# Narrow attentions: head rows spread by products instead of transfers, and dummy products on TensorE

## The chip, the cores and the metric

The kernel runs on one Trainium2 chip, on all eight cores. Each core works on one sequence of 512 tokens with 128 features, and no core waits for another. The metric is the device time in microseconds (us) of the slowest core. The program is written by hand engine by engine, with semaphores: TensorE (PE, matrix products; PEld its weight loads), VectorE (DVE), ScalarE (ACT), GpSimd (POOL) and SyncE (SP, which here only issues transfers).

## The reference

Eight layers in a row, each added to x after a layer norm. Cut to what matters:

```python
x = x + patched_attn(ln(x))    # 16 heads of 8 features, each block of 128 tokens for itself
x = x + product_key_ffn(ln(x)) # ffn0
x = x + wide_attn(ln(x))       # 16 heads of 64 features
x = x + product_key_ffn(ln(x)) # ffn1, the same weights
x = x + attn_a(ln(x))          # attn1: 16 heads of 8 features over all 512 tokens
x = x + linear_ffn(ln(x))      # lin0: two linear maps without activation
x = x + attn_b(ln(x))          # attn2: as attn1, fused qkv weights
x = x + linear_ffn(ln(x))      # lin1, the same weights

def attention(x, Wq, bq, Wk, bk, Wv, bv, Wo, bo):   # patched, attn_a and attn_b, per head h
    q, k, v = x @ Wq + bq, x @ Wk + bk, x @ Wv + bv
    w = softmax(q[h] @ k[h].T / sqrt(8))
    return concat(w @ v[h]) @ Wo + bo
```

## The kernel before

The stages follow each other with a barrier between them (`Scope.clear`, L50). `narrow_attention` is used three times: as *patch* (`local=True`), *attn1* and *attn2*. x stays in SBUF as four tiles of 128 tokens.

**Start of a stage.** VectorE takes the statistics (L584 to L589), GpSimd the inverse root (L595), VectorE normalises (L600, four instructions). TensorE transposes the four tiles (L435), ScalarE copies them to SBUF as `xnT` (L308). TensorE makes q (L439), k (L440) and v (L443). A product of float32 operands of 512 columns stands in the trace as two records.

**The stacks.** q and k are each split into a rounded part a (ScalarE, L313) and the rest b (VectorE, L358), both float32r, so that one product over a, a, b against a, b, a has nearly full precision. For this `stackQ` and `stackK` of [128, 16 heads, 512] hold, for each head, 8 dimensions times three copies in rows 0 to 23, zeros, and in row 127 the row of maxima (against a row of minus ones). To write them SyncE issues six transfers of 256 KB (L258, `stack`), each from a [128, 512] tile to 8 partitions, and one for the minus ones (L143). The zeros come from memsets: of patch on GpSimd, VectorE and ScalarE at the start, of attn1 and attn2 on GpSimd in ffn1. TensorE waits for all six at the head of the loop (`rows_in`).

**The loop.** For each head, q times k goes to PSUM for the maxima (L466, patch L464), VectorE reduces (L378, L374), TensorE transposes the maxima (L473), VectorE casts them (L386) and SyncE writes them to row 127 of `stackQ` (L271). Then TensorE makes k times q with that row, so that the maxima are taken off (L489, patch L486), ScalarE takes exponentials (L321), TensorE weighs the values for groups of four heads in four column strips (L508, patch L505). The group's result is copied (L329), transposed (L517) and normalised (L392, L395). Scores for maxima run LEAD heads ahead: 3 in attn, 8 in patch, where the maxima of four heads go together and one product with the identity (L450) follows each head of the lead. There are three PSUM banks for maxima and three for exponentials. All engines work in program order.

**Meanwhile.** In patch the fold of the product-key weights (L668 to L684), in attn1 that of the linear weights (L1071 to L1094) runs after v, as `meanwhile`.

## Time and profile before

| | before |
|---|---|
| median of 3 runs | 609.21 us (605.1 to 610.11) |
| span of the profiled execution, its slowest core | 604.0 us (the eight cores: 598.4 to 604.0) |
| PE busy | 425.1 us, 70% |
| DVE busy | 311.5 us, 52% |
| ACT busy | 251.6 us, 42% |
| POOL busy | 156.6 us, 26% |
| stage starts on VectorE: ffn0, wide, ffn1, attn1, lin0, attn2, lin1 | 105.8, 165.4, 313.3, 374.7, 480.2, 489.0, 593.0 us |

### The profile page before, as it was taken

Reading aid. Unit: us, or ns where it says so; the run is one execution under the profiler, and the core shown is the slowest. Engines: PE = TensorE matmul, PEld = TensorE weight load, DVE = VectorE, ACT = ScalarE, POOL = GpSimd, SP = SyncE. Lnnn points to the kernel's source line nnn. Section 1 sums busy time; section 2 is a strip of 40 time slices with the busy share of each in tenths; the row PEclk is TensorE's granted clock in tenths of the full one; section 3 lists DMA queues with packets and bytes.
Section 4 is the critical chain, followed back from the end, with each engine's and each line's share of the span. In section 5 each row is a group of like instructions: output and inputs, shape, how many; then the busy total and the mean of one; then the engine's idle time right before and its main releaser. Section 6 shows DMA issues by size and latency. Waiting matters only on the chain. (4 is left out here: it accounts for less than half of the span.)

```text
span 604.0 us, 6224 instructions; the slowest of 8 cores (598.4 to 604.0 us)
## 1 busy us (share of the span) xinstructions
PE 425.1 (70%) x2132; PEld 259.0 (43%) x2132; DVE 311.5 (52%) x703; ACT 251.6 (42%) x453; POOL 156.6 (26%) x120
## 2 busy tenths in 40 slices
PE   0406987757857899999957687506999560199983
PEld 0306864327834455556533287303454240044522
DVE  7103411699468666665237993205984230098812
ACT  3200232375246777774404670100867120057650
POOL 9600000652030655555516656000000020000001
PEclk9855556679959999999988689755999755599996
DMA  3751000600000000000013000251000005300000
GB/s 87 122 70 16 1 2 0 141 1 2 0 0 1 0 2 0 2 1 2 0 40 27 1 1 1 37 56 14 2 1 2 2 1 63 41 1 2 1 1 17
DMA packets 18878, 11.48 MB, mean 19 GB/s; under 512 B 11024, under 2 KB 15888, under 8 KB 18848
## 3 DMA queue, kind: packets, MB, share of 16 engines
q1 hardware_dynamic: 18176, 9.58, 10.6%
q0 software_dynamic: 672, 1.51, 1.3%
q8 instruction: 17, 0.28, 0.2%
q14 instruction: 13, 0.11, 0.1%
HBM read 5.91 MB, written 0.26 MB: 10 GB/s over the span
## 5 line engine op out<-in xcount | busy, mean ns | idle before, releaser
L378 DVE TENSOR_REDUCE attn_rowmax<-banks 128x1 f32<-128x512 f32 x128 | 80.3, 674 | 61.3 <-PE banks L466 61.3
L321 ACT ACTIVATE attn_probs<-banks 128x512 f32<-128x512 f32 x128 | 70.2, 599 | 93.3 <-PE banks L489 93.0
L466 PE MATMUL banks<-attn_stackK,attn_stackQ 127*128 127x512 f32 x128 | 62.0, 510 | 54.0 <-DMA attn_stackK<-attn_k_b 53.1
L466 PEld LDWEIGHTS banks<-attn_stackK,attn_stackQ 127*128 127x128 f32 x128 | 26.4, 208 | 86.5 <-DMA attn_stackK<-attn_k_b 28.4
L1426 DVE TENSOR_REDUCE wide_rowmax<-banks 128x1 f32<-128x512 f32 x64 | 43.9, 691 | 31.9 <-PE banks L1526 31.5
L592 POOL MEMSET lin_power<- 128x4 f32 x2 | 0.2, 101 | 199.3 <-POOLq L50 199.3
L489 PE MATMUL banks<-attn_stackQ,attn_stackK 128*128 128x512 f32 x128 | 50.7, 411 | 1.1 <-ACT attn_probs L321 0.9
L1359 ACT ACTIVATE wide_probs<-banks 128x512 f32<-128x512 f32 x64 | 36.8, 596 | 31.3 <-PE banks L1555 29.1
L464 PE MATMUL banks<-patch_stackK,patch_stackQ 127*128 127x128 f32 x64 | 17.5, 424 | 27.2 <-DMA patch_stackK<-patch_k_b 27.2
L1305 POOL TENSOR_TENSOR wide_part_sums<-wide_probs 128x512 f32<-128x512 f32 x15 | 19.1, 1274 | 66.4 <-ACT wide_probs L1359 66.4
L321 ACT ACTIVATE patch_probs<-banks 128x512 f32<-128x512 f32 x16 | 9.6, 597 | 61.0 <-PE banks L486 61.0
L1569 PE MATMUL banks<-wide_probs,wide_v 128*64 128x512 f32 x128 | 34.3, 616 | 0.0
L374 DVE TENSOR_REDUCE patch_rowmax<-banks 128x4 f32<-128x512 f32 x16 | 11.1, 692 | 43.0 <-PE banks L464 43.0
L508 PE MATMUL banks<-attn_probs,attn_v_one 128*32 128x512 f32 x256 | 32.9, 602 | 0.0
L995 PE MATMUL banks<-ffn_diag,ffn_gate 128*128 128x128 f32 x256 | 30.1, 276 | 2.3 <-DVE ffn_gate L920 2.3
L794 POOL TENSOR_TENSOR ffn_pair<-ffn_sim 128x2048 f32<-128x2048 f32 x8 | 30.1, 3774 | 5.3 <-ACT ffn_sim L823 5.3
L995 PEld LDWEIGHTS banks<-ffn_diag,ffn_gate 128*128 128x128 f32 x256 | 29.5, 192 | 4.1 <-DVE ffn_gate L920 2.6
L1526 PE MATMUL banks<-wide_k_aa,wide_q_ab 128*128 128x512 f32 x64 | 27.0, 430 | 4.0 <-ACT wide_k_aa L1344 1.5
L912 DVE SCALAR_TENSOR_TENSOR ffn_gate<-ffn_pair,ffn_best,ffn_gate 128x512 f32<-128x512 f32 x32 | 29.3, 972 | 0.0
L489 PEld LDWEIGHTS banks<-attn_stackQ,attn_stackK 128*128 128x128 f32 x128 | 24.1, 192 | 10.5 <-issue 5.0
L464 PEld LDWEIGHTS banks<-patch_stackK,patch_stackQ 127*128 127x128 f32 x64 | 15.4, 330 | 28.5 <-issue 28.5
L1554 PE MATMUL banks<-wide_q_ab,wide_k_aa 128*128 128x512 f32 x64 | 26.3, 411 | 0.5 <-ACT wide_probs L1359 0.5
(252 smaller groups left out, 838.3 us busy)
## 6 DMA issues: line engine op xcount, KB each, us to landing
attn_stackQ<-attn_q_a SPq DMA_DIRECT2D x4, 256.0 KB
attn_stackK<-attn_k_a SPq DMA_DIRECT2D x4, 256.0 KB
patch_stackQ<-patch_q_a SPq DMA_DIRECT2D x2, 256.0 KB
patch_stackK<-patch_k_a SPq DMA_DIRECT2D x2, 256.0 KB
wide_w_q_whole<-in_L_attn_b_kernel_dram SPq DMA_DIRECT2D x1, 512.0 KB, 5.3
wide_w_k_whole<-in_L_attn_b_kernel_dram SPq DMA_DIRECT2D x1, 512.0 KB, 7.1
wide_w_wv<-in_L_attn_b_kernel_dram SPq DMA_DIRECT2D x1, 512.0 KB, 7.2
wide_w_wo<-in_L_attn_b_WO_dram SPq DMA_DIRECT2D x2, 256.0 KB, 5.9
```

The source lines that it names most:

```text
L321: act.activation(probs[:, head % SLOTS, SEQ * unit:SEQ * (unit + 1)], ps_exp[(UNITS * head + unit) % 3], ACT.Exp, scale=D ** -0.5).then_in ...
L378: dve.tensor_reduce(rowmax[:, slot, col + u:col + u + 1], ps_max[(UNITS * head + u) % 3], AX.X, ALU.max).then_inc(max_done, 1)
L464: last = pe.matmul(bank[:, tile(t)], q[:, tile(t)], k[:, tile(t)], start=True, stop=True)
L466: last = pe.matmul(bank[:], q[:, tile(u)], k, start=True, stop=True)
L489: last = pe.matmul(bank, stackK[:, head, tile(u)], stackQ[:, head, :], start=True, stop=True)
L508: last = pe.matmul(pv_banks[group][32 * j:32 * (j + 1), :], lhs, probs[:, head % SLOTS, SEQ * kt:SEQ * (kt + 1)], start=(kt == 0), stop=(k ...
L794: pool.tensor_tensor(pair[:, n], sim[:, n, 0, :, 0:ROWS].unsqueeze(3) .to_broadcast([P, PK_HEADS, ROWS, KEYS]), sim[:, n, 1].unsqueeze(2). ...
L912: dve.scalar_tensor_tensor(gate[:, b, h, :], pair[:, n, h].rearrange("p a k -> p (a k)"), best[:, n, h, TOP - 1:TOP], gate[:, b, h, :], AL ...
L995: last = pe.matmul(ps_gate[b][:, P * c:P * (c + 1)], gate[:, b, h, P * c:P * (c + 1)], diag[:, b, h, :], start=(h == 0), stop=(h == PK_HEA ...
L1359: act.activation(probs[:, pair % 2, h, SEQ * kt:SEQ * (kt + 1)], ps_exp[j % 2], ACT.Exp, scale=SCALE)\
L1426: dve.tensor_reduce(rowmax[:, pair % 2, unit:unit + 1], ps_max[unit % 2], AX.X, ALU.max)\
L1569: last = pe.matmul(ps_pv[D * j:D * (j + 1), :], v[:, kt, D * head:D * (head + 1)], probs[:, pair % 2, j, SEQ * kt:SEQ * (kt + 1)], start=( ...
```

## The change

`NarrowBuffers` with its stacks goes, and `Spread` comes: a constant matrix of zeros and ones. With it TensorE copies the 8 dimensions of each of four heads to rows 0 to 23 of a strip of 32 rows: for each group of four heads two products of 512 columns (part a, then part b added) for q and two for k. ScalarE copies the result from PSUM (VectorE the first q). Row 24 of each strip takes the maxima; in `k_rows` the bias of the copy sets it to -1.

- In patch a product takes the 32 rows of its head. A step is two heads, and each fourth of a tile is scored for both heads of maxima and exponentials in turn (`score_pairs`), in four different strips.
- In attn1 and attn2 a product takes 64 rows, which hold two heads. `q_rows` exists twice there, with the other head's rows set to zero by a mask as the scale of the copy. The heads go in the order 0, 2, 1, 3 of a group, so that scores for maxima (three steps ahead) and for exponentials lie in different halves of the rows.
- The row of maxima is transposed, cast and sent in each step, also in patch.
- The bias of v is multiplied by Wo on TensorE and added to x with bo; v has no bias of its own.
- xnT is copied in two halves, and q is projected in two halves.
- The folds of weights move: product-key to the start of ffn0, linear to the start of lin0.
- Dummy products of the identity, 512 columns each (`keep_clock_up`): two ahead of the first transposes of patch, attn1, attn2, ffn1, wide and lin1, one behind the k projection of patch, attn1 and attn2.
- Gone are the memsets of the stacks, those of `zero` and `minus_one`, and the product with the identity in patch's lead. That of `v_one` runs once, in patch, behind the inverse root.

```diff
-            def stack(n, part, done, rows):
-                sp.wait_ge(done, 1)
-                for row in rows:
-                    tile = stackQ if n == "q" else stackK
-                    sp.dma_start(tile[D * row:D * (row + 1), :, :].bitcast(F32),
-                                 part[:].bitcast(F32)).then_inc(rows_in, 16)
-
-            sp.wait_ge(buffers.stack_zero, 2 * HEADS)
...
+            for step in range(STEPS):
+                heads = heads_at(step)
+                group, first = heads[0] // GROUP, 32 * (heads[0] % GROUP) + MAX_ROW
+                rows = q_rows[first:first + 32 * (len(heads) - 1) + 1:32, group, kind_of(heads[0]), :]
+                sp.wait_ge(misc_free, misc.index(f"max{step}") + 1)
+                sp.dma_start(rows.bitcast(F32), maxT[:, step % 2, :].bitcast(F32)).then_inc(maxrow_in[step % 2], 16)
...
+            copy("k", 0)
+            if not local:
+                act.wait_ge(first_q_done, 1)
+                copy("q", 0)
+            act.wait_ge(spread.v_zero, 2)
+            for n, group in spreads[2:7]:
+                copy(n, group)
...
+                    if step < 2 and half:
+                        copy("kq"[step], 3)
...
+            keep_clock_up(pe, ps_max[0], ident, 2)
...
+            pe.matmul(ps_proj["k"], wk, xnT[:], start=True, stop=True).then_inc(proj_full["k"], 1)
+            keep_clock_up(pe, ps_max[0], ident, 1)
+
+            def spread_group(n, group):
+
+                rows = slice(32 * group, 32 * (group + 1))
+                for part, done in ((part_a, a_done), (part_b, b_done)):
+                    index = 0 if part is part_a else 1
+                    pe.wait_ge(done[n], 1)
+                    last = pe.matmul(ps_spread[n, group], spread.of(n, index)[rows, :], part[n][rows, :],
+                                     start=(index == 0), stop=(index == 1))
+                last.then_inc(spread_full, 1)
...
+            spread_group("k", 0)
+            spread_group("q", 0)
+            pe.wait_ge(bias_ready, 1)
...
+            spread_group("k", 1)
+            spread_group("q", 1)
...
+            def operands(step, unit):
+                head = heads_at(step)[unit if local else 0]
+                j = head % GROUP
+                rows = slice(32 * j, 32 * (j + 1)) if local else slice(64 * (j // 2), 64 * (j // 2 + 1))
+                return q_rows[rows, head // GROUP, kind_of(head), :], k_rows[rows, head // GROUP, :]
...
+            for step in range(STEPS):
+                max_step = step + LEAD if step + LEAD < STEPS else None
+                kts = range(step % PER_GROUP * TURNS, (step % PER_GROUP + 1) * TURNS)
+                if local:
+                    score_pairs(max_step, step)
+                else:
+                    score_units(max_step, step, (0, 1))
+                if step + AHEAD < STEPS:
+                    max_transpose(step + AHEAD)
+                if not local:
+                    score_units(max_step, step, (2, 3))
+                if out_group_at(step) is not None:
+                    group_transpose(out_group_at(step))
+                if step >= PER_GROUP:
+                    for kt in kts:
+                        weigh_values(step // PER_GROUP - 1, kt)
+                if step < 2:
+                    pe.wait_ge(copy_done, copied(*("q", 2) if step == 0 else ("k", 3)))
+                    spread_group("kq"[step], 3)
...
+def keep_clock_up(pe, bank, ident, products):
+
+
+    for n in range(products):
+        pe.matmul(bank, ident[:], ident[:].unsqueeze(1).to_broadcast([P, TILES, P]), start=True, stop=True)
```

## Rows read from the trace of the kernel before

**Rows 1.** the page's groups: line, engine, operation, count, busy, mean ns, idle before.
```profile
L321 ACT ACTIVATE attn_probs<-banks 128x512 f32<-128x512 f32 x128 | 70.2, 599 | 93.3 <-PE banks L489 93.0
```

**Rows 2.** the waits of the kernel: engine, line, what it waited for, us, times, longest.
```profile
PE banks L466 <- DMA attn_stackK<-attn_k_b: 53.1, 2, 28.2
...
PE banks L464 <- DMA patch_stackK<-patch_k_b: 27.2, 1, 27.2
```

**Rows 3.** windows of two attention loops: us, busy of each engine, granted clock, DMA share.
```profile
61.00:84.00 23.00, 21.95 (x131) 18.32 (x130) 7.08 (x14) 6.46 (x11) 0.00 (x0) 0.50 0.01 2
...
414.00:478.00 64.00, 60.90 (x298) 29.57 (x297) 43.96 (x88) 37.41 (x69) 0.00 (x0) 0.93 0.00 1
```

**Rows 4.** timeline of the patch stage's start: start us, us, engine, line, operation.
```profile
6.25 5.28 POOL L132 MEMSET patch_stackQ<- 128x6144 f32 x1
...
6.46 7.82 DVE L600 TENSOR_SCALAR patch_xn<-x,patch_mean_var,patch_rstd 128x128 f32<-128x128 f32 x4
...
50.28 1.09 PE L464 MATMUL banks<-patch_stackK,patch_stackQ 127*128 127x128 f32 x4 [27.20 <-DMA patch_stackK<-patch_k_b]
```

**Rows 5.** timeline of the patch loop and of its last instruction.
```profile
61.51 1.05 PE L486 MATMUL banks<-patch_stackQ,patch_stackK 128*128 128x128 f32 x4
...
84.21 0.66 PE L505 MATMUL banks<-patch_probs,patch_v_one 128*32 128x128 f32 x8
...
93.54 1.12 PE L486 MATMUL banks<-patch_stackQ,patch_stackK 128*128 128x128 f32 x4
...
103.72 0.69 DVE L415 TENSOR_TENSOR x<-x,banks 128x512 f32<-128x512 f32 x1 [3.51 <-PE banks L557]
```

**Rows 6.** the transfers out of patch_maxT, landing time.
```profile
DMA to landing us min/median/max: 1.7/1.7/1.8
```

**Rows 7.** timeline of attn1 from its first instruction to its first maxima.
```profile
374.69 0.87 DVE L584 BATCH_NORM_STATS2 attn_stats<-x 128x6 f32<-128x128 f32 x4 [0.94 <-PEq L50]
...
377.26 1.11 DVE L600 TENSOR_SCALAR attn_xn<-x,attn_mean_var,attn_rstd 128x128 f32<-128x128 f32 x4 [1.20 <-POOL attn_rstd L595]
...
379.68 2.05 PE L439 MATMUL banks<-attn_xnT,attn_w 128*128 128x512 f32 x2 [0.78 <-ACT attn_xnT L308]
...
384.19 0.75 DVE L358 SCALAR_TENSOR_TENSOR attn_k_b<-banks,attn_w_bk,attn_k_a 128x512 fp32r<-128x512 f32 x1 [0.81 <-ACT attn_k_a L313]
...
412.93 3.54 PE L466 MATMUL banks<-attn_stackK,attn_stackQ 127*128 127x512 f32 x6 [24.86 <-DMA attn_stackK<-attn_k_b]
...
413.73 3.68 DVE L378 TENSOR_REDUCE attn_rowmax<-banks 128x1 f32<-128x512 f32 x6 [25.26 <-PE banks L466]
```

**Rows 8.** timeline of the attn1 loop.
```profile
417.32 0.27 DVE L386 CAST attn_maxT<-banks 4x128 fp32r<-4x128 f32 x1
...
449.71 1.07 PE L508 MATMUL banks<-attn_probs,attn_v_one 128*32 128x512 f32 x8
...
450.71 0.50 PE L466 MATMUL banks<-attn_stackK,attn_stackQ 127*128 127x512 f32 x1
...
461.94 0.28 DVE L386 CAST attn_maxT<-banks 4x128 fp32r<-4x128 f32 x1 [1.16 <-PE banks L473]
```

**Rows 9.** windows of one and two us: the clock as attn1 and attn2 begin.
```profile
377.00:378.00 1.00, 0.34 (x2) 0.27 (x2) 0.74 (x3) 0.00 (x0) 0.22 (x1) 0.83 0.00 0
...
532.00:534.00 2.00, 1.62 (x5) 0.71 (x6) 2.00 (x5) 0.00 (x0) 0.00 (x0) 1.00 0.00 1
```

**Rows 10.** timeline of attn2, first instruction of its VectorE and first scores.
```profile
488.97 0.87 DVE L584 BATCH_NORM_STATS2 attn_stats<-x 128x6 f32<-128x128 f32 x4 [1.12 <-PEq L50]
...
526.58 3.57 PE L466 MATMUL banks<-attn_stackK,attn_stackQ 127*128 127x512 f32 x6 [28.21 <-DMA attn_stackK<-attn_k_b]
```

**Rows 11.** timeline of the end: eight records in attn2 and eight in the last stage.
```profile
590.22 1.16 PE L557 MATMUL banks<-attn_w,attn_outT_all 128*128 128x128 f32 x8 [0.69 <-ACT attn_outT_all L340]
...
597.92 2.07 PE L1159 MATMUL banks<-lin_w_folded,lin_xnT 128*128 128x128 f32 x8 [0.69 <-ACT lin_xnT L1137]
```

**Rows 12.** timeline of the second product-key stage's start.
```profile
315.89 2.83 DVE L600 TENSOR_SCALAR ffn_xn<-x,ffn_mean_var,ffn_rstd 128x128 f32<-128x128 f32 x4 [1.20 <-POOL ffn_rstd L595]
```

More of the change, by code:

```diff
@@ L361, in _ @@
[L361 to L368 removed]
+            dve.wait_ge(bias_full, 1)
@@ new lines, in _ @@
+                if t % 2:
+                    last.then_inc(xnT_full, 1)
+            if out_major:
+                pe.wait_ge(w_ready, 1)
+            else:
+                pe.wait_ge(weights.qk_loaded, 16 * weights.QK_LOADS)
+            for half in range(2):
+                pe.wait_ge(xnT_done, half + 1)
+                columns = slice(2 * P * half, 2 * P * (half + 1))
+                last = pe.matmul(ps_proj["q"][:, columns], wq, xnT[:, columns], start=True, stop=True)
+            last.then_inc(proj_full["q"], 1)
```

549 lines of the change are left out of this document (302 added, 247 removed).

## The prediction

> **What bounds the kernel now.** I read the waits of the kernel first, because 604.0 us of span hold only 425 us of TensorE and 312 of VectorE: something neither engine does must set the time. Two waits stand out: TensorE sat 53.1 us in two pieces for the transfer that writes attn_k_b into the stack, and 27.2 us in one for the same transfer of the patch stage [rows 2]. The reader should see the size: 80 us, 13% of the span, in three places where all five engines are still. Next come the windows, which show what each loop lives on. In the patch loop TensorE is busy 21.95 of 23 us at a granted clock of 0.50, its lower level of 1.2 GHz; VectorE has 7.08 and ScalarE 6.46. In the attn1 loop TensorE has 60.90 of 64 at 0.93, and VectorE 43.96 [rows 3]. So three waits for transfers, one loop bound by TensorE at half clock, and two loops that TensorE and VectorE share. Last I read the timelines of each stage's start and end, for the pieces of the sum.
>
> **Before each loop: the stacks give way to products.** Six transfers of 256 KB and the row of minus ones go; in their place each group of four heads costs two products of 512 columns for q and two for k, and copies on ScalarE.
>
> *attn1.* VectorE starts the stage at 374.69, has xn by 378.37 and the last half of k at 384.94; the first scores run at 412.93 [rows 7]. The clock fell during the wait for xn: 0.83 in the microsecond after 377 [rows 9]. Two dummy products there are each what a q projection is, 2.05 us with its latency at the lower level [rows 7]; at the higher one they take about 1.7 together and end before xn is ready, so they cost nothing and hold the clock. Without that cover (clock already low) they take 3.4 us and push the first transpose by 1.2. At full clock q and k projections fall from about 3.7 to 1.9 us and the halved copy of xnT gives 0.4: k's second half at about 382.2. Behind it lie the second product of k (0.2), q (0.4), V in eight records (1.1, as the eight of 1.16 [rows 11]), and k and q of group 1 (0.9): first scores at 385.0. ScalarE needs 0.6 us a copy [rows 1], three of them in this stretch, under TensorE's work. Gain 27.9 us; at half clock it is 25.
>
> *attn2.* From 488.97 to 526.58 it takes 37.6 us [rows 10]; by the same working 10.4. Gain 27.2.
>
> *patch.* Here a second thing is late. GpSimd's memset of 5.28 us and the four normalisations overlap, and those take 7.82 us [rows 4] against 1.11 in attn1 [rows 7]: VectorE stands while GpSimd fills. The large memsets go; that of v_one stays right behind rstd. The nearest row is the second product-key stage, where the same memset stretches the four to 2.83 [rows 12]. So xn is ready at 6.46 + 2.83 = 9.3 instead of 14.3. From xn to the last half of k it is 6.6 us in attn1 [rows 7], less 0.8 for halves: 15.1. Then 3.5 to 4 us for the products as above, between the two clock levels: first scores at 18.5, where they were at 50.28 [rows 4]. Gain 31.8, bounds 30 and 33. The dummies wait only for the identity, far ahead of xn, and cost nothing.
>
> **The loops.** *Three leading steps of patch.* 50.28 to 61.51 is 11.2 us [rows 4, 5]. Now six heads instead of eight go ahead, without a dummy each, and VectorE paces them: two reductions of about 0.65 and a cast of 0.3 a step, 5.3 us with two spread products. Gain 5.9.
>
> *Patch loop.* Sixteen heads from 61.51 to 94.66 are 33.2 us, 4.15 for two [rows 5]. A new step has two heads: sixteen products of 128 columns, a transpose, two groups of values of 0.6 us each [rows 5], half a group transpose. If the products lie in different rows of the array and run together, they take 0.9 to 1.7 instead of 3.4 us, and the step 2.5 to 3.3. The new wait is the row of maxima, sent each step instead of every four heads: transpose 0.4, cast 0.3, landing 1.7 [rows 6], some 3 us with VectorE's turn; behind it stand the next exponential's scores, and ScalarE waits for those. One whole step and the values lie between, so it is just covered; in the first two steps, without values, it sets the pace at about 2.8. I take 25 us for eight steps, 3.1 each. Gain 8.0. Bounds: 20 us (VectorE and the row of maxima pace it) and 33 (no overlap).
>
> Whether products in different rows overlap, the trace doesn't show. In columns it does: eight records of 512 columns, two for each of four heads, need 1.07 us [rows 8], where one after another at 2.4 GHz they would need 3.4. I take the overlap in rows by that nearest row. The Trainium skill, page "TensorE: Matmul & The Clock Gate", section "Part 3: Packing small matmuls", says the same of rows: products in different groups of 32 rows start about 4 ns apart. By it the sixteen would take a quarter and the loop nearer 22 us than 25.
>
> *attn loops.* VectorE reduces six tiles in 3.68 us, a pitch of 0.60 [rows 7]. Four and the cast are 2.6 us a step, with a normalisation in four steps 2.7. The casts of the first and last head lie 44.6 us apart, 2.97 a step [rows 8]: 0.25 is TensorE's. With scores of two heads in different halves of the rows, TensorE needs 0.9 + 1.0 + 0.3 = 2.2 us a step and VectorE sets it. I take 2.5 of the possible 3.7 us back. Against it stand ScalarE's three copies in the first two steps: 1.9 us, with a slack of 0.2 to 0.5 a step, since an exponential is 0.6 [rows 1]; VectorE is held up through the scores in TensorE's queue. I charge 1.0. Gain 1.5 in each; bounds -2 and +3.
>
> **The other stages.** The fold of the product-key weights moves from patch, where a wait hid it, into ffn0. Its transposes lie ahead of xn; its products and a copy of 0.6 us lie behind: +1.8 us, less about 1.1 as the clock rises earlier. I take +0.7 (0 to +2). In ffn1 v_one's memset is gone: the normalisations take 1.11 instead of 2.83 [rows 7, 12], 1.7 us, and a first projection at full clock gives 1.5 more: 3.2. The linear fold moves into lin0, ahead of xn, about 2.8 us of work in a wait of 3; eight records then take 1.16 instead of 2.07 [rows 11]. Gain 1.0 (-1.5 if the clock is low). lin1 has dummies instead: 1.3. In wide xn is late by other work and the dummies change nothing: 0.
>
> **Sum.** 31.8 + 5.9 + 8.0 - 0.7 + 3.2 + 27.9 + 1.5 + 1.0 + 27.2 + 1.5 + 1.3 = 108.6. The profiled span of 604.0 becomes 495.4. The median of the runs, 609.2, lies 5.2 above that span: 500.6, so 500 us.
>
> **The rivals.**
>
> *No overlap in rows (B).* The products then take as long as 128 rows do. Against it speak the columns [rows 8]. Price: patch loop +8, its leading steps +3, attn loops +2.5 each: 517 us.
>
> *Half clock in both attn loops (C).* Products of 64 rows may not hold the clock. For it: the patch loop stayed at 0.50 with TensorE busy 95% [rows 3]. Against: as VectorE paced the 127-row products at the start of attn2, the clock was full [rows 9]. Price: scores 1.7, values 1.9, transpose 0.4 make a step 4.0 instead of 2.8: 12 steps are 14 us, with start and end 18 for each stage: 536 us.
>
> *Changes of shape cost (D).* A value group takes 1.00 us to the next scores [rows 8], while two times 512 columns at 2.4 GHz are 0.85: 0.15 for a change there and back. The new step adds one more around the transpose of maxima: 40 steps at 0.15 to 0.2, 6 to 8 us where nothing covers it: 507 us. The Trainium skill, page "TensorEngine Tiling (Array Packing)", section "Key Properties", says that a change of tiling mode drains the engine; the 0.15 us agree.
>
> *All loops at VectorE's pace (E).* The patch steps take 2.4 us and the attn ones 2.65: 490 us.
>
> *Slower (F).* The score products of 32 or 64 rows run at the pace of a full-precision product, 0.85 us for 512 columns instead of 0.21. An attn step is then 8 x 0.85 + 1.3 = 8.1 us against 2.97: 164 us in 32 steps and some 30 in patch: about 690 us. From 0.6 us a product on it eats the gain. Against it: stacks of 127 rows run in 0.40 to 0.50 us with latency [rows 8], and nothing ties that to 128.
>
> *The wait stays (G)* is a size only: the weights fetched ahead now move when the first rows of maxima do, worth up to 5 us, inside the range.
>
> **How the numbers follow.** My forecast A has 0.50, B 0.14, C 0.12, D 0.09, E 0.12, F 0.03. The range 486 to 524 reaches from E with its bounds past B and leaves out C and F, 0.15. All but F are faster by over 1%, about what a measurement here can tell from no change: faster 0.97, same 0, slower 0.03.
>
> **What would show it.** Right: no wait of over 5 us for a transfer; first scores near 18.5 us, and 10 to 11 us into attn1 and attn2; casts 2.7 to 2.8 us apart in attn and 3 apart in patch; clock 1.00 through the attn loops; four products of patch within the time of one or two. Wrong: a clock of 0.50 in attn with steps of 4 us (C), products of one step in single file (B), gaps around the transposes (D), scores longer than 0.6 us (F), or ScalarE's copies ahead of the first exponentials holding TensorE.

## The result, and the profile after

The changed kernel took 509.2 us in the median of its four runs (501.7 to 527.0) against 607.6 for the kernel before on the same chip (median of four runs, three of which give the 609.2 above). At times part of the cores of a chip were granted a lower clock than the rest, which lengthened the wide attention by 12 us and more: the ratio of the two kernels, 0.828 with an interval of 0.823 to 0.833, is that of runs without it, and stages are compared below on cores without it, except in experiments 5, 6 and 12 and in the trace of experiment 9, where every core had it. The forecast of 500 with its range of 486 to 524 holds the time. The profiled execution has a span of 499.6 us (495.5 to 499.6 over the cores), where 495.4 was forecast.

The page of the kernel after: spans, busy times, clock and two groups, the one that answers to [rows 1] and the reductions that VectorE paces the loops with.

```profile
span 499.6 us, 6475 instructions; the slowest of 8 cores (495.5 to 499.6 us)
...
PE 420.1 (84%) x2210; PEld 236.8 (47%) x2210; DVE 304.5 (61%) x710; ACT 264.6 (53%) x490; POOL 131.8 (26%) x111
...
PEclk9855697999799999999998979995999859559998
...
L385 DVE TENSOR_REDUCE attn_rowmax<-banks 128x1 f32<-128x512 f32 x128 | 81.3, 680 | 13.4 <-PE banks L515 12.9
L330 ACT ACTIVATE attn_probs<-banks 128x512 f32<-128x512 f32 x128 | 67.8, 601 | 23.8 <-PE banks L522 23.5
```

TensorE is busy for nearly as long as before (420 us after 425), but of 500 instead of 604: what went is standing still. ScalarE's wait ahead of the exponentials fell from 93.3 [rows 1] to 23.8 us. The three waits for the stacks [rows 2] are gone; the one wait of TensorE for a transfer that is left in a narrow attention is this one of the list of waits:

```profile
PE banks L514 <- DMA patch_q_rows<-patch_maxT: 4.2, 1, 4.2
```

By stages, each from VectorE's first statistics to the next stage's (patch from the start of the span), as the median over the eight cores in us:

| stage | before | after | gained | forecast |
|---|---|---|---|---|
| patch | 106.5 | 58.3 | 48.1 | 45.7 |
| ffn0 | 57.9 | 58.1 | -0.2 | -0.7 |
| wide | 147.5 | 147.5 | 0 | 0 |
| ffn1 | 59.7 | 56.8 | 2.9 | 3.2 |
| attn1 | 104.7 | 79.1 | 25.7 | 29.4 |
| lin0 | 8.8 | 8.6 | 0.2 | 1.0 |
| attn2 | 104.0 | 79.1 | 24.9 | 28.7 |
| lin1 | 10.9 | 9.9 | 1.1 | 1.3 |

patch gave 2.4 us more than forecast, the two attentions 3.7 and 3.8 us less. The experiments look for what the attentions lack, and for what each part of the change is worth.

Timeline of the kernel after, core 2, from the start of attn1 to its first scores, then its first and last cast of maxima; it answers to [rows 7, 8].

```profile
321.63 0.87 DVE L673 BATCH_NORM_STATS2 attn_stats<-x 128x6 f32<-128x128 f32 x4 [0.95 <-PEq L50]
322.24 1.88 PE L650 MATMUL banks<-ident 128*128 128x512 f32 x4
324.19 1.11 DVE L689 TENSOR_SCALAR attn_xn<-x,attn_mean_var,attn_rstd 128x128 f32<-128x128 f32 x4 [1.20 <-POOL attn_rstd L684]
324.59 1.09 PE L442 MATMUL banks<-ident,attn_xn 128*128 128x128 f32 x4 [0.47 <-DVE attn_xn L689]
...
327.55 1.02 PE L650 MATMUL banks<-ident 128*128 128x512 f32 x2
...
332.39 0.96 PE L515 MATMUL banks<-attn_k_rows,attn_q_rows 64*128 64x512 f32 x3
...
336.73 0.27 DVE L392 CAST attn_maxT<-banks 4x128 fp32r<-4x128 f32 x1
```

The two dummies end at 324.1, ahead of xn, and the first scores run 10.8 us into the stage, where they ran at 38.2. The last cast starts at 381.52, so the loop between the first and the last takes 44.8 us; it was 44.6 [rows 8]. Windows of the same core (us, busy of PE, PEld, DVE, ACT, POOL, granted clock): the lead, the first steps, the steps with values.

```profile
330.00:334.00 4.00, 3.59 (x18) 2.29 (x16) 1.83 (x3) 3.50 (x6) 0.77 (x1) 1.00 0.00 0
336.00:350.00 14.00, 14.00 (x38) 5.95 (x37) 10.99 (x22) 7.75 (x14) 0.00 (x0) 0.50 0.01 2
352.00:382.00 30.00, 28.77 (x173) 10.41 (x171) 27.84 (x56) 22.73 (x44) 0.00 (x0) 1.00 0.01 2
```

Ahead of the loop the clock of this core is full, as the dummies should have it. It falls 2.6 us behind the first scores, to 1.2 GHz, for 17 us, and is full again once the values run. In twelve of the sixteen attention stages (two on each of eight cores) it fell 2.0 to 4.7 us behind the first scores; in the other four, attn1 of cores 1, 3, 6 and 7, it was down as they began or 0.2 us later. In all sixteen it stayed down for 17 to 27 us. The granted clock also has a reading of 0.81 in some of the windows below, which is a level of its own and no mix of the other two.

### The profile page after: what moved, and what is told of

Read it like the earlier page. It is cut to its first block and busy times, and to the rows that moved or that the text cites. A ratio compares the mean times of both kernels' runs of the same rounds, so it can differ in the third digit from the quotient of the medians.

```text
span 499.6 us, 6475 instructions; the slowest of 8 cores (495.5 to 499.6 us)
## 1 busy us (share of the span) xinstructions
PE 420.1 (84%) x2210; PEld 236.8 (47%) x2210; DVE 304.5 (61%) x710; ACT 264.6 (53%) x490; POOL 131.8 (26%) x111
## 5 line engine op out<-in xcount | busy, mean ns | idle before, releaser
L385 DVE TENSOR_REDUCE attn_rowmax<-banks 128x1 f32<-128x512 f32 x128 | 81.3, 680 | 13.4 <-PE banks L515 12.9
L330 ACT ACTIVATE attn_probs<-banks 128x512 f32<-128x512 f32 x128 | 67.8, 601 | 23.8 <-PE banks L522 23.5
L515 PE MATMUL banks<-attn_k_rows,attn_q_rows 64*128 64x512 f32 x128 | 61.6, 563 | 1.1 <-DVE attn_rowmax L385 1.0
L522 PE MATMUL banks<-attn_q_rows,attn_k_rows 64*128 64x512 f32 x128 | 58.5, 533 | 0.9 <-ACT attn_probs L330 0.9
L515 PEld LDWEIGHTS banks<-attn_k_rows,attn_q_rows 64*128 64x128 f32 x128 | 25.7, 229 | 34.0 <-issue 22.7
L1411 POOL TENSOR_TENSOR wide_part_sums<-wide_probs 128x512 f32<-128x512 f32 x15 | 19.1, 1273 | 65.8 <-ACT wide_probs L1465 65.8
L582 PE MATMUL banks<-attn_probs,spread_v_one 128*32 128x512 f32 x256 | 33.7, 616 | 0.0
L1090 PEld LDWEIGHTS banks<-ffn_diag,ffn_gate 128*128 128x128 f32 x256 | 29.4, 192 | 4.0 <-DVE ffn_gate L1009 3.0
L522 PEld LDWEIGHTS banks<-attn_q_rows,attn_k_rows 64*128 64x128 f32 x128 | 24.6, 214 | 8.4 <-issue 5.0
L1661 PE MATMUL banks<-wide_q_am,wide_k_b 65*128 65x512 f32 x64 | 25.3, 396 | 0.0
L1078 PE MATMUL banks<-ffn_xnT,ffn_w_wg 128*128 128x512 f32 x16 | 11.2, 788 | 16.7 <-DVE ffn_mlp_silu L1029 16.7
L650 PE MATMUL banks<-ident 128*128 128x512 f32 x30 | 18.2, 728 | 6.6 <-PEq L50 5.1
L937 ACT ACTIVATE ffn_gate<-ffn_pair,ffn_neg_best 128x512 f32<-128x512 f32 x32 | 20.4, 707 | 0.0
```

What stands on the lines that cost most here:

```text
L330: act.activation(probs[:, slot, first:first + SEQ], ps_exp[(UNITS * step + unit) % 3], ACT.Exp, scale=D ** -0.5).then_inc(exp_done, 1)
L385: dve.tensor_reduce(rowmax[:, step % 2, u:u + 1], bank, AX.X, ALU.max).then_inc(max_done, 1)
L515: return pe.matmul(bank, q[:, tile(unit)], k, start=True, stop=True)
L522: return pe.matmul(bank, k[:, tile(unit)], q, start=True, stop=True)
L582: last = pe.matmul(pv_banks[group][32 * j:32 * (j + 1), :], lhs, probs[:, slot, SEQ * kt:SEQ * (kt + 1)], start=(kt == 0), stop=(kt == TIL ...
L1090: last = pe.matmul(ps_gate[b][:, P * c:P * (c + 1)], gate[:, b, h, P * c:P * (c + 1)], diag[:, b, h, :], start=(h == 0), stop=(h == PK_HEA ...
```

## The experiments

**1 and 2. The dummies: none, and only those ahead.**

```diff
-    for n in range(products):
+    for n in range(0):
```

> The changed kernel without any dummy product of the identity; all else as it is. Theory 1 (the dummies bring TensorE's full clock to the start of a stage): the transposes, projections and spread products ahead of the first scores run at the granted clock of 0.50. In attn1 that stretch is 8.2 us at full clock in the changed kernel (324.19 to 332.39); TensorE's part of it would take some 2.9 us more. ffn1 loses 1.5, lin1 0.9, patch 2 to 3 of its stretch from 8.9 to 17.07. attn2 loses less, 1.5, because its two dummies there ran at 0.50 themselves and held the first transpose back by about 1 us. Sum 8 to 9 us, a span near 508. Theory 2 (the clock rises by itself, since TensorE is busy in these stretches anyway): under 2 us, a span of 500 to 502, and the granted clock reads 1.00 by the k projections.

Measured: the four cores whose wide attention took 147 to 148 us have spans of 507.5 to 510.4 us, 10.5 to 13.4 above the median core after (497.0). ffn1 took 57.9 to 59.5 us instead of 56.8, attn1 81.2 to 82.7 instead of 79.1, attn2 83.1 to 84.9 instead of 79.1, lin1 11 instead of 9.9, patch 58.0 to 60.5 instead of 58.3. In attn1 the first scores came 13.6 us into the stage instead of 10.8. Here is the clock of core 1 there (the stage starts at 323.0):

```profile
323.00:326.00 3.00, 0.64 (x5) 0.44 (x5) 1.73 (x11) 0.60 (x1) 1.11 (x2) 1.00 0.00 0
326.00:333.00 7.00, 6.10 (x16) 3.56 (x16) 2.40 (x6) 2.17 (x5) 0.42 (x1) 0.76 0.00 0
333.00:340.00 7.00, 6.98 (x20) 3.87 (x18) 3.23 (x5) 3.83 (x6) 0.85 (x1) 0.57 0.00 0
```

So the dummies bring the full clock to the start of a stage, theory 1, and 18.2 us of TensorE's time buy 10 to 13. attn2 surprised: dummies that themselves began at the half clock, where I had expected the smaller loss, are worth most, 4 to 6 us.

```diff
             pe.matmul(ps_proj["k"], wk, xnT[:], start=True, stop=True).then_inc(proj_full["k"], 1)
-            keep_clock_up(pe, ps_max[0], ident, 1)
```

> The changed kernel with the dummies ahead of the first transposes of every stage and without the one behind the k projection of patch, attn1 and attn2. The run without any dummy lost 2.8 us to the first scores of attn1 and 3.9 to those of attn2. Theory 1 (the dummies ahead bring the clock up and the work behind them keeps it; the one behind k covers only a wait of under 1 us for ScalarE): stages as in the changed kernel to within 0.5 us, or 0.3 faster since 0.9 us of products leave TensorE's queue. Theory 2 (TensorE stands long enough between the k projection and the first part of k for the clock to fall there): attn1 and attn2 each 1 to 2 us longer to the first scores, 11.8 to 12.8 us into attn1 instead of 10.8, and the granted clock reads 0.50 from some 8 us into the stage.

Measured: cores of 499.7 to 502.7 us; median of attn1 79.9 instead of 79.1, of attn2 80.6 instead of 79.1. Both expectations missed in part. The first scores of attn1 came 10.7 to 11.6 us into the stage instead of 10.7 to 11.0, and the first cast, by the median over the cores, 16.9 us into it instead of 15.7 (attn2 17.6 instead of 16.0). The clock was down to 0.50 as the first scores began in 14 of the sixteen stages, where the changed kernel has that in three. The single dummy behind k is worth about 2 us in the two stages together (0.8 and 1.6 by the medians), and it works by when the clock falls, not by whether.

**3 and 4. Dummies for the kernel before, and dummies in the lead.**

The kernel before with dummies added at the same places, nothing else:

```diff
+            keep_clock(pe, ps_xnT, ident, 2)
             for t in range(TILES):
                 pe.wait_ge(xn_done, t + 1)
```

> The kernel before with the dummy products alone: two of 512 columns ahead of the first transposes of every stage, one behind the k projection of patch, attn1 and attn2. Transfers of head rows stay. Theory 1 (what the dummies give is given back in the wait for the transfers of head rows only in part): the projections end some 1.5 us earlier, and since the transfers are issued from there, patch, attn1 and attn2 gain about 1 us each; ffn1, lin0 and lin1 about 1 each; sum 4 to 6 us, ratio 0.990 to 0.993. Theory 2 (they cost as much as they give, as in attn2 of the changed kernel): within 0.3 per cent.

Measured: 624.5 us against 628.6, which says little, as nearly all of these runs have a longer wide attention. By stages, on the four cores without that (spans of 596.0 to 603.9 us, the kernel before has 598.4 to 604.0): attn1 103.2 to 103.9 instead of 104.7, attn2 102.9 to 104.7 instead of 104.0, lin0 about 8.0 instead of 8.8, lin1 9.8 to 11.3 instead of 10.9; patch, ffn0 and ffn1 were scattered by 1 to 2 us both ways. So some 1 us in attn1 and 1 in lin0, and no gain that the whole span shows: neither theory's total is confirmed. In front of a wait for a transfer of 25 us an earlier projection still moves the transfer, but only by that.

Then one product of the identity, 128 columns, ahead of each product for the maxima in the lead and the first four steps of the changed kernel:

```diff
                         wait_for_max(max_step, unit)
+                        if exp_step is None or exp_step < 4:
+                            bank = ps_max[(UNITS * max_step + unit) % 3]
+                            pe.matmul(bank[:, 0:P], ident[:], ident[:], start=True, stop=True)
```

> The changed kernel with one more product of the identity, 128 columns, ahead of every product for the maxima in the three leading steps and the first four steps of attn1 and attn2. Theory 1 (the clock fell at 335.5 and 423.7 because TensorE has only a 64-row score product for each reduction of 0.66 us on VectorE there): the granted clock stays at 1.00, the three or four steps with a pair of spread products fall from 3.7 to about 2.7 us, and the loops (casts, first to last) from 44.8 and 46.2 us to 41 to 42, so the span is 492 to 493. Theory 2 (half clock costs nothing since VectorE paces these steps, and the 3.7 us are the copies on ScalarE): the clock is 1.00 but the steps stay at 3.7, span 499 to 500. Theory 3 (the added products are themselves in the way, 28 in a stage at 0.23 us, and break the overlap of products in two row strips): span 501 to 504.

Measured: 20 us worse in each stage, attn1 98.5 and attn2 100.2 us on the two cores with the highest clock. The third theory had the direction, but a span of 501 to 504, where these cores have 540.8 and 542.4. Windows of core 3 in attn1:

```profile
332.00:336.00 4.00, 4.00 (x17) 2.31 (x16) 1.43 (x3) 2.90 (x5) 0.00 (x0) 1.00 0.00 0
338.00:350.00 12.00, 12.00 (x28) 6.38 (x27) 5.21 (x9) 1.66 (x3) 0.00 (x0) 0.50 0.01 2
```

TensorE is busy without a pause, half of its products have all 128 rows, and the clock falls all the same. At the half clock each added product starts only 0.72 us after the score product ahead of it and the next score product another 0.72 later, so the steps took 5.8 to 6.9 us. Between these score products a dummy is no filler.

**5 to 7. How many rows, and is it overlap.**

Score products of attn1 and attn2 over all 128 rows (first line), or over rows 0 to 63 alone (second); both leave the real scores out:

```diff
+                if not local:
+                    return part_a["q"][:], part_b["k"][:]
...
+                    return part_a["q"][0:64, :], part_b["k"][0:64, :]
```

> attn1 and attn2 of the changed kernel with every score product over all 128 rows (operands: the whole projected q and the remainder part of k, so the scores are not the reference's; the real scores are left out). Count of products, waits and columns are as before; no two products can lie side by side in strips. Theory 1 (the smaller row count of the products is what let the clock fall in the lead): the granted clock stays at 1.00 through lead and first steps of both stages, as it did in attn2 of the kernel before with 127-row products. Theory 2 (the low share of TensorE's time between reductions does it, whatever the rows): the clock falls some 3 us after the first scores, as now. Cost of lost overlap at full clock: eight products of 0.34 and four of 0.34 for values in a step, 3.2 to 3.6 us a step against 2.7, so 5 to 10 us a stage; span 510 to 520.

> As the run over 128 rows, but every score product over rows 0 to 63 (real scores again left out). It is the changed kernel's shape without any overlap between strips. Theory 1 (rows): the clock falls in the lead as in the changed kernel and the first steps, with ten products one after another at 0.60 us, take 5 to 6 us each instead of 2.7 to 3.7; span 520 to 530, more than the run over 128 rows. Theory 2 (share of time): same clock and same time as the run over 128 rows.

Windows of the lead, the first and the later steps in attn2 over 128 rows (core 0, stage from 437.7), then the loop over 64 rows in one strip (core 1, attn2 from 455.8):

```profile
449.00:453.00 4.00, 3.65 (x12) 1.98 (x12) 2.18 (x4) 2.63 (x6) 0.00 (x0) 0.81 0.00 0
455.00:469.00 14.00, 13.65 (x50) 7.21 (x49) 13.83 (x27) 11.81 (x22) 0.00 (x0) 1.00 0.01 2
470.00:500.00 30.00, 29.55 (x160) 14.73 (x159) 24.46 (x49) 20.09 (x39) 0.00 (x0) 1.00 0.00 1
```

```profile
471.00:526.00 55.00, 55.00 (x140) 26.65 (x139) 32.84 (x57) 25.09 (x42) 0.00 (x0) 0.50 0.00 1
```

Over 128 rows the granted clock never read 0.50 in the lead or the first-to-last cast of ten of the sixteen stages, and did so for 7 to 13 us in the other six; in the changed kernel all sixteen had 17 to 27 us. Over 64 rows in one strip it read 0.50 for 54 us and more in every stage. Both runs have the same count of products, the same waits and operands from the same tiles, so with fewer rows the clock stays lower here: theory 1, though not in every stage. (The clock of 0.81 stood in whole stages on that chip, whatever the step did.)

The steps give the price of overlap as well. At the full clock a step with values takes 3.17 us over 128 rows, as in the kernel before, 3.43 over 64 rows in one strip, and 2.70 in the changed kernel, whose 64-row products lie in two strips in turn (VectorE, busy 27.84 of 30 us there, sets this pace). So overlap is worth 0.73 us a step at equal rows, and 0.47 against products of 128. At the half clock a step with values in one strip takes 6.17 us. The stages: one strip took 107.8 to 118.8 us (attn1) and 103.8 to 119.9 (attn2). Over 128 rows attn1, mostly at 0.81, took 84.9 to 88.4 us; attn2 took 78.5 to 79.2 on the five cores whose clock never read 0.50 in its lead and loop, and 83.4 to 83.8 on the other three. The changed kernel has 79.1 there: what its overlap gains, its clock and its changes of shape take back.

The other way round, the kernel before with rows 64 to 126 and 64 to 127 of its stacks in attn1 and attn2 (the rest of each score left out):

```diff
-                    q, k = stackQ[0:MAX_ROW, head, :], stackK[0:MAX_ROW, head, :]
+                    first_row = 0 if local else 64
+                    q, k = stackQ[first_row:MAX_ROW, head, :], stackK[first_row:MAX_ROW, head, :]
```

> The kernel before with the score products of attn1 and attn2 over its rows 64 to 126 for the maxima and 64 to 127 for exp (the products' other half is left out, so the scores are not the reference's). Everything else, the 127-row kernel's order, dummies and transfers, is as it was. There the clock read 1.00 from two microseconds behind the first scores of both stages to their end, and the leading steps took 2.59 us. Theory 1 (the smaller row count lets the clock stay low or fall): it reads 0.50 through the lead and the first steps, which take 4 to 5.5 us each, and the stage grows by 12 to 28 us, as with 64 rows in one strip in the new order. Theory 2 (the order of the new kernel, with its spread products in the lead, does it): clock and stage as before, 104 to 105 us.

Windows of its attn1 on core 0 (first scores at 408.6), and those of the kernel before itself on core 2 (first scores at 410.8):

```profile
412.00:416.00 4.00, 4.00 (x9) 1.90 (x9) 4.00 (x9) 0.00 (x0) 0.00 (x0) 0.50 0.00 1
417.00:488.00 71.00, 71.00 (x192) 33.91 (x194) 40.22 (x69) 32.02 (x54) 0.00 (x0) 0.50 0.00 1
```

```profile
412.00:416.00 4.00, 4.00 (x8) 1.77 (x7) 4.00 (x9) 0.00 (x0) 0.00 (x0) 0.50 0.00 0
417.00:419.00 2.00, 1.80 (x7) 0.79 (x5) 2.00 (x5) 0.30 (x1) 0.00 (x0) 0.98 0.00 0
419.00:440.00 21.00, 20.77 (x93) 10.18 (x92) 19.75 (x39) 16.88 (x30) 0.00 (x0) 1.00 0.01 2
```

Same order, same pace of VectorE in the lead (the first casts are 2.6 us apart in both), and the same 4.00 of 4 us of TensorE; with 127 rows the clock is back 6.3 us behind the first scores (3.4 to 9.1 over all stages), with 63 and 64 it stays at 0.50 for 81 (54 to 82), attn1 and attn2 take 125 to 138 us and the kernel 659. Rows 64 to 126 of the stacks hold only zeros, so from this run alone the operands could be the cause; over 64 rows in one strip the operands were the projections, and the clock stayed down as well. The two together show it: in this kernel the clock stays down longer with fewer rows a product, in the old order of the work and in the new. The run also corrects my expectation that the clock was full within two microseconds of the first scores.

**8. Where the first steps lose: 32 rows.**

```diff
-    KINDS = 1 if local else 2
+    KINDS = 1
...
-                rows = slice(32 * j, 32 * (j + 1)) if local else slice(64 * (j // 2), 64 * (j // 2 + 1))
+                rows = slice(32 * j, 32 * (j + 1))
```

> attn1 and attn2 take each head's operands from its own 32 rows, as patch does, in place of 64 rows with the other heads' half masked out: no second kind of q, so four copies on ScalarE fewer in a stage and no mask. The order of heads and the steps stay. Theory 1 (the copies for the second kind of q, 0.60 us each, and their waits stretch the steps that hold spread products): each of the three or four steps of 3.7 us falls by 0.6, span 3 to 4 us less, 496. Theory 2 (those steps are set by TensorE at half clock): the steps stay, and the start saves only the masked copy ahead of the first scores, 0.6 us a stage, span 498 to 499. Theory 3 (fewer rows a product let the clock fall earlier or stay low longer than the 15 us it did): slower, 502 to 506.

Measured: 82.3 to 89.0 us in attn1, 83.2 to 96.0 in attn2, slower, theory 3: the clock read 0.50 for 37 to 72 us of a stage, and steps with values took 4.42 to 4.47 us in it. But the start held the clue. Step by step, casts of maxima in us, of attn1 in the first two and of attn2 in the third:

```
after    (64 rows)  3.75 2.65 3.70 3.75 2.65 2.59 ...   clock 0.50
rows_32             2.59 2.59 2.72 2.59 2.63 2.60 ...   clock 0.50
rows_128            2.59 2.59 2.60 2.84 2.59 2.59 ...   clock 0.81, then 1.00
```

The first two have the same half clock, and the second takes 1.1 us less in each of three steps. These are the steps around spread products. TensorE's timeline of the changed kernel there (core 2; the number in brackets is the time it stood before):

```profile
336.15 1.22 PE L515 MATMUL banks<-attn_k_rows,attn_q_rows 64*128 64x512 f32 x2
...
337.30 0.28 PEld L463 LDWEIGHTS banks<-attn_q_a,spread_matrix 32*128 32x128 f32 x1 [0.65 <-issue]
337.30 0.79 PE L463 MATMUL banks<-attn_q_a,spread_matrix 32*128 32x512 f32 x1
337.89 0.62 PE L463 MATMUL banks<-attn_q_b,spread_matrix 32*128 32x512 f32 x1
338.44 0.50 PEld L515 LDWEIGHTS banks<-attn_k_rows,attn_q_rows 64*128 64x128 f32 x2 [0.65 <-DVE attn_rowmax L385]
338.45 1.22 PE L515 MATMUL banks<-attn_k_rows,attn_q_rows 64*128 64x512 f32 x2
```

No other engine releases the spread pair; the idle time behind it is put down to VectorE, so this timeline alone doesn't say how much of it the pair causes. I read it so: TensorE lets its products with 64 rows leave before it loads weights for one with 32, and again on the way back. In the run with 32 rows throughout, the pair starts beside the scores. The size depends on the clock. In attn2 of core 6 the same pair ran at the full clock, and its step took 2.70 us instead of 3.75:

```profile
424.17 0.18 PEld L463 LDWEIGHTS banks<-attn_q_a,spread_matrix 32*128 32x128 f32 x1 [0.25 <-issue]
424.86 0.54 PEld L515 LDWEIGHTS banks<-attn_k_rows,attn_q_rows 64*128 64x128 f32 x2 [0.40 <-issue]
```

The transposes of maxima, with 128 rows, show the same in the changed kernel: their weight load follows idle time of 0.65 us at the half clock and 0.36 at the full one where no engine releases it, and mostly of under 0.1 in the run over 128 rows.

**9. Spread products with 64 rows.** If that reading is right, a matrix over 64 rows with zeros in the neighbour's half removes it, with nothing else touched.

```diff
+                    first = P * (2 * "qk".index(n) + index)
+                    matrix = spread.of(n, index) if local else spread.matrix_64[:, group % 2, first:first + P]
...
-                rows = slice(32 * group, 32 * (group + 1))
+                rows = slice(32 * group, 32 * (group + 1)) if local else slice(64 * (group // 2), 64 * (group // 2 + 1))
```

> In attn1 and attn2 the spread products take 64 rows (a 0/1 matrix with zeros for the neighbouring group) instead of 32, so that they have the rows of the score products around them; the matrices are set up once at the end of patch. Theory 1 (TensorE empties between a 32-row and a 64-row product: in the changed kernel it stands 0.65 us ahead of each spread pair and 0.65 behind it, and in the 32-row run, where both kinds have 32 rows, the same steps took 2.6 us at the half clock against 3.7): the first, third and fourth step fall from 3.75 to 2.6 to 2.8, the loops from 44.8 to 41.3 to 42, the lead by another 1, so each of attn1 and attn2 ends 3.5 to 4.5 us sooner, 78 to 80 become 74.5 to 75.5. Theory 2 (the 3.7 us come from the second kind of q copied on ScalarE, which the 32-row run also left out): the steps stay at 3.7 and the stages at 78 to 80. patch: unchanged to within 0.6 us.

Measured: 496.8 us, ratio 0.816 (0.812 to 0.819) to the kernel before, where the changed kernel has 0.828. The trace is of its slowest execution, 637 us. There the first steps of attn1, on core 3, whose clock read 0.50 in them, take 2.59, 2.58, 2.73 and 3.55 us instead of 3.75, 2.65, 3.70 and 3.75, and the last kernel below has the same four within 0.01. Theory 1 holds for the first and third step. The copies on ScalarE are all still there, so they were not the cause in these. The fourth stays long at the half clock, and no run separates what is left in it.

**10 and 11. The row of maxima behind the weights fetched ahead.**

```diff
             if prefetch is not None:
+                pool.wait_ge(maxrow_in[1], 16)
                 prefetch(pool)
```

> In patch GpSimd waits until the first two rows of maxima are in before it issues the later weights' transfers. Theory 1 (those transfers hold up the row of maxima): the wait of 4.20 us ahead of the first scores for exp in patch shrinks to about the 1.5 to 2 us of an unhindered row, so patch ends 2.2 to 2.7 us earlier, and if the clock then stays at 1.00 in the loop, 1 to 3 us more; span 494 to 497. Theory 2 (the wait is the latency of a transfer on one of the queues and would be there anyway): wait 3.5 to 4.2, span 499 to 500. The price that could turn it: the transfers now run beside rows 2 to 4, each of which has two steps (4.8 us) of slack, so under Theory 1 they delay a step by up to 1 us at most.

Measured: patch 56.3 to 58.2 us (median 57.2) instead of 56.4 to 59.3 (58.3): 1.1 us, where 2.2 at least was expected. The wait of 4.2 us for the row is gone (the second cast follows the first by 1.95 us and the third by 2.06, where it was 5.65), but two later steps stretched to 3.3 and 3.5 us, which take 2.2 and 2.6 in the last kernel below. The collision had moved on to later rows, and the clock fell some 3 us behind the first scores as before. So in the last kernel the transfers wait for the seventh row, and with it come the 64-row spread products and another bank for the first spread of q:

```diff
+                pool.wait_ge(maxrow_in[0], 16 * 4)
...
-        ps_spread = {("q", 0): ps_max[0], ("k", 0): ps_max[1], ("v", 0): ps_pv, ("k", 1): ps_exp[1],
+        ps_spread = {("q", 0): ps_max[2], ("k", 0): ps_max[0], ("v", 0): ps_pv, ("k", 1): ps_exp[1],
```

> Three edits together: the 64-row spread products of the run before; the first spread of q in another bank, so that the first two score products no longer wait for the masked copy of q; and in patch the later weights' transfers only behind the seventh row of maxima. Theory 1 (all three lie on the path): attn1 and attn2 75 each or 0.5 less, patch 55 to 56.5 against 56.4 to 59.3 in the changed kernel, since no step then meets those transfers; sum over the stages 9 to 11 us below the changed kernel, undisturbed cores at 486 to 489. Theory 2 (the late transfers end after patch and hold up the product-key stage): that stage grows from 58.1 by 1 to 5 us and eats the gain of patch. Theory 3 (the earlier first product only waits at the third, for the same copy): no gain from the bank, 0.0 against 0.6.

Measured: 495.1 us (493.7 to 495.2), ratio 0.814 (0.811 to 0.817), better than both kernels, but not to be told from experiment 9's 0.816 by the whole time. By stages, patch 55.7 (median), attn1 76.1, attn2 75.6, ffn0 58.1 to 58.4 on seven of eight cores (60.8 on the eighth), spans of 484.8 to 493.2: theory 1 for the spread products and the transfers, theory 3 for the bank (first scores at 10.7 us as before). A line of patch and the window of attn1's first steps, core 2:

```profile
22.14 0.44 PE L529 MATMUL banks<-patch_k_rows,patch_q_rows 32*128 32x128 f32 x1 [0.64 <-DMA patch_q_rows<-patch_maxT]
```

```profile
336.00:350.00 14.00, 14.00 (x46) 8.24 (x46) 13.19 (x26) 10.18 (x19) 0.00 (x0) 0.51 0.01 2
```

The wait for the row is 0.64 instead of 4.20 us. In the same window as above, at the same half clock, VectorE works 13.19 of 14 us instead of 10.99: its pace sets most of these steps again. What the half clock still costs shows between two cores of this kernel. Core 1 had 10 us of it in attn1 and needs 73.9 us, core 2 had 20 and needs 76.3; 1.7 of the 2.4 us lie in the seventh step, as the values begin (2.68 and 4.42 us), and 0.4 in the fourth.

**12. patch without overlap** (heads 1 to 3 of each group take head 0's operands; their real scores are left out).

```diff
-                rows = slice(32 * j, 32 * (j + 1)) if local else slice(64 * (j // 2), 64 * (j // 2 + 1))
+                rows = slice(0, 32) if local else slice(64 * (j // 2), 64 * (j // 2 + 1))
```

> patch alone changed: every head takes its operands from rows 0 to 31 (heads 1, 2 and 3 of each group use head 0's operands, so their real scores are left out). Nothing else changes. Theory 1 (four products in four strips run side by side and this carries the step of 2.37 us at the half clock): sixteen products in one strip take 16 x 0.20 or more, at half clock, 3.5 to 5 us a step, so eight steps cost 9 to 20 us more; span 509 to 520. Theory 2 (the step is set by VectorE: four reductions and a cast, 2.4 us, TensorE has room): patch unchanged, span 499 to 500.

Measured: patch 69.7 to 72.6 us instead of 58.3. The products of one step, in the changed kernel and in this run:

```profile
33.16 0.47 PE L514 MATMUL banks<-patch_k_rows,patch_q_rows 32*128 32x128 f32 x1
33.17 0.47 PE L521 MATMUL banks<-patch_q_rows,patch_k_rows 32*128 32x128 f32 x1
33.17 0.47 PE L514 MATMUL banks<-patch_k_rows,patch_q_rows 32*128 32x128 f32 x1
33.17 0.47 PE L521 MATMUL banks<-patch_q_rows,patch_k_rows 32*128 32x128 f32 x1
33.44 0.41 PE L514 MATMUL banks<-patch_k_rows,patch_q_rows 32*128 32x128 f32 x1
...
33.87 0.41 PE L514 MATMUL banks<-patch_k_rows,patch_q_rows 32*128 32x128 f32 x1
```

```profile
41.93 0.47 PE L514 MATMUL banks<-patch_k_rows,patch_q_rows 32*128 32x128 f32 x1
42.21 0.41 PE L521 MATMUL banks<-patch_q_rows,patch_k_rows 32*128 32x128 f32 x1
...
45.20 0.41 PE L521 MATMUL banks<-patch_q_rows,patch_k_rows 32*128 32x128 f32 x1
```

Four products of four strips start within 0.01 us; the sixteen are off after 0.7 us. In one strip they have a pitch of 0.21 and need 3.3. At a clock of 0.50 in both, the steps between casts from the third on take 2.1 to 2.6 us with overlap (4.1 the last) and 4.0 to 4.9 without: theory 1.

## Why the prediction was right, and where it was not

**The waits for the stacks**, the main term, came as worked out: first scores at 17.07 us in patch (18.5 forecast), 10.8 into attn1 (10.3) and 11.5 into attn2 (10.4). The patch figure is better because xn was ready at 8.93 and not at 9.3, and the products behind the k projection ran at the full clock; those for q and k took 2.05 and 1.91 us, nearly twice what they take in attn1. The attn2 figure failed at the words "by the same working": the clock was at 0.50 when that stage began, its dummies took 3.10 us and held back the first transpose. The prediction had priced that under attn1, "Without that cover", at 1.2, and did not carry it over. Experiment 1 shows that they are worth it even so.

**Patch.** From the first to the last product for exponentials the loop takes 20.9 us, where it took 32.7: 11.8 gained and not 8.0, with steps of 2.06 to 2.65 us and two of 4.4. The overlap in rows, taken from the columns, is real and full. Against it stands the one wait of 4.2 us for the first row of maxima behind the transfers fetched ahead, which the prediction had as a size only (G, "up to 5 us"). With it the leading steps take 7.9 to 9.3 us over the cores, not 5.3. Experiments 10 and 11 show that it is those transfers: behind the seventh row of maxima they leave 0.64, and the leading steps take 5.8 to 6.0. So patch's sum, 45.7 against 48.1, is closer than its terms are, which is in part luck.

**Attention loops.** This is the step that failed: "Gain 1.5 in each". The loops take 44.8 and 46.2 us on the slowest core and 44.8 to 46.5 over all, against 44.6: a loss of 0.2 to 1.9, still inside the bounds of -2 and +3. The sign "clock 1.00 through the attn loops" did not come either.
- The 2.5 us "back" are there and more: in attn1 of the slowest core the nine later steps take 25.7 us instead of 29.1.
- The six first steps take 19.1 us instead of 15.5. "Against it stand ScalarE's three copies" charged 1.0 for them and named the wrong cause: the spread products cost 1.1 us in each of three steps, at the half clock, by the change between 32 and 64 rows. I had that mechanism as a rival (D), but put it around the transpose of maxima with 0.15 to 0.2 us. It is 0.65 each way at the half clock, at the spread products, and at the full clock 0.25 and 0.40; the transposes show such idle time as well. (The 0.15 rests on 0.85 us for "two times 512 columns at 2.4 GHz", which plain division makes 0.43; 0.85 fits what the two records of a float32 product of 512 columns take, 1.02 us with latency in attn1 of the kernel after.) The Trainium skill, page "TensorEngine Tiling (Array Packing)", section "Key Properties", says a change of tiling mode drains the engine: the trace agrees, with 0.65 us, and experiment 9 shows what it costs.
- Rival C, the half clock, came in half: "products of 64 rows may not hold the clock" is what happened for 17 to 27 us a stage. Its price, 4.0 us a step, did not, since most steps at the half clock came before the values ran, when the overlap of two heads keeps TensorE short enough. Where it lasted into them, it cost: attn1 of the changed kernel took 77.4 to 78.2 us on the four cores whose clock fell 2.5 us and more behind the first scores, and 79.9 on the four where it was down as they began. The argument against it fell with experiments 5 to 7: the row of attn2 that spoke for a held clock [rows 9] came from products with 127 rows, and that was the very thing the change took away.

**Rival B**, no overlap, was priced at 11 us in patch and 2.5 in each attention; the runs show 12.5 in patch and 25 to 41 in an attention stage. The second price took the full clock for given, and without overlap the stage spends most of its loop at 0.50.

**Smaller terms.** ffn1 2.9 (3.2) and lin1 1.1 (1.3) are right. ffn0 cost 0.2 instead of 0.7, within its bounds; no run takes the fold by itself. lin0 gained 0.2 at the median and lost 1.9 on the slowest core, where the fold ran at the half clock and held the transposes of xn; the bound "-1.5 if the clock is low" was the case on that core.

```profile
401.91 1.11 DVE L689 TENSOR_SCALAR lin_xn<-x,lin_mean_var,lin_rstd 128x128 f32<-128x128 f32 x4 [1.21 <-POOL lin_rstd L684]
402.99 1.92 PE L1173 MATMUL banks<-lin_w_w2T,lin_w_w 128*128 128x128 f32 x8
404.70 1.06 PE L1259 MATMUL banks<-ident,lin_xn 128*128 128x128 f32 x4
```

The span came out 4.2 us above the forecast, less than the attentions' shortfall of 7.5, mainly because patch missed the other way by 2.4 (stage medians don't add up to the span of one core). The total is closer than its terms, and that is luck.

What stays open: why six of the sixteen stages over 128 rows still lost the clock, what is left in the fourth step, and whether some arrangement of 64-row products would hold the clock; no run here did.

## What to carry to other kernels

When a stack written by transfers stands between projection and scores, products that spread the rows on TensorE can replace it: 38 us to the first scores became 11 here; but give every product near them the same number of rows, since a change between 32 and 64 rows cost 0.65 us each way at the half clock. Before cutting the rows of a product, ask what the clock will do: read the granted clock of a stretch with the old rows as evidence for the old rows only, and weigh what overlap gives against what the clock may take. Dummies ahead of a stage's first transposes were cheap and good here, where TensorE waits anyway, and did harm between the score products; and bulk transfers fetched ahead should start behind the small ones that a loop waits for.

## What was unexpected of the hardware

- At the half clock, TensorE's weight loads stood for 0.65 us at a change from 64-row to 32-row products and again on the way back; at the full clock for 0.25 and 0.40.
- With products of 64 rows the granted clock stayed at 0.50 for 71 of 71 us in which TensorE was busy throughout, where 127-row products in the same order had it at 1.00 some 3 to 9 us behind the first of them.
- With a product of the identity of 128 columns ahead of each, 64-row score products came 1.44 us apart at the half clock, and the clock did not stay up although the identity uses all 128 rows.
- Over 128 rows without overlap attn2 took 78.5 to 79.2 us where the clock held, as long as with overlapping 64-row products where it did not (79.1).
- Four 32-row products in four strips start within 0.01 us of each other; in one strip their pitch at the half clock is 0.21 us.
